# Output projection of a second batch as a stage of the local attention's pipeline

**Profiler page.** The page is one execution under the profiler, slowest core; times in us unless marked ns, Lnnn a source line. Parts: engine busy times, 40 slices in busy tenths (PEclk is TensorE's granted clock), DMA queues, the critical chain, the costliest instruction groups (busy, mean ns, idle before and its releaser), DMA issues. The chain is left out here.

```text
span 1158.6 us, 23134 instructions
## 1 busy us (share of the span) xinstructions
PE 1078.5 (93%) x8352; PEld 662.9 (57%) x8352; DVE 900.7 (78%) x1584; ACT 637.3 (55%) x1000; POOL 721.6 (62%) x526
## 2 busy tenths in 40 slices
PE   6784799999999999999999999779999898999988
PEld 4552445555554555455455546637777695777678
DVE  6995768777877788777887765669988589888867
ACT  3442365666566566666656654046666455666554
POOL 3662266667666666766666675699986337666526
PEclk9996799999999999999999999979999999999999
DMA  8899421524315143252333200201111100111111
GB/s 257 280 276 343 91 65 38 119 51 105 69 44 120 38 91 75 65 114 44 79 79 74 47 12 20 92 9 31 33 37 37 26 2 19 32 32 33 33 26 36
DMA packets 83457, 89.03 MB, mean 77 GB/s; under 512 B 32740, under 2 KB 66064, under 8 KB 83344
## 3 DMA queue, kind: packets, MB, share of 16 engines
q1 hardware_dynamic: 83344, 87.55, 29.9%
HBM read 53.57 MB, written 24.25 MB: 67 GB/s over the span
## 5 line engine op out<-in xcount | busy, mean ns | idle before, releaser
L825 DVE CUSTOM_DVE_ANT_0 junk<-psum,alibi 128x1024 bf16<-128x1024 f32 x256 | 312.6, 1221 | 135.2 <-PE psum L892 126.3
L797 ACT ACTIVATE E<-psum,keybias_sb 128x1024 f32<-128x1024 f32 x256 | 275.0, 1113 | 178.9 <-PE psum L916 165.6
L734 POOL TENSOR_TENSOR xpos_sb<-xpos_sb,E 128x1024 f32<-128x1024 f32 x96 | 231.3, 2410 | 127.8 <-ACT E L797 123.3
L928 PE MATMUL psum<-E,V 128*64 128x512 f32 x1024 | 247.9, 605 | 0.0
L892 PE MATMUL psum<-KH,QH 64*128 64x512 f32 x512 | 121.2, 469 | 15.8 <-DVE M L825 8.2
L928 PEld LDWEIGHTS psum<-E,V 128*64 128x64 f32 x1024 | 62.1, 136 | 117.7 <-issue 111.3
L738 POOL TENSOR_TENSOR xpos_sb<-xpos_sb 128x1024 f32<-128x1024 f32 x32 | 76.0, 2376 | 68.9 <-DVE xpos_sb L835 68.9
L892 PEld LDWEIGHTS psum<-KH,QH 64*128 64x128 f32 x512 | 49.7, 190 | 109.8 <-DVE M L825 93.3
L916 PE MATMUL psum<-QH,KH 64*128 64x512 f32 x512 | 102.4, 396 | 0.7 <-DVE M L825 0.7
L916 PE MATMUL psum<-QL,KH 64*128 64x512 f32 x512 | 101.5, 392 | 0.0
L916 PE MATMUL psum<-QH,KL 64*128 64x512 f32 x512 | 101.4, 392 | 0.0
(11 more groups left out here) (145 smaller groups left out, 2088.9 us busy)
## 6 DMA issues: line engine op xcount, KB each, us to landing
QH<-qa_scratch SPq DMA_DIRECT2D x64, 256.0 KB, 4.7
qa_scratch<-tH SPq DMA_DIRECT2D x8, 1024.0 KB, 5.6
qa_scratch<-tL SPq DMA_DIRECT2D x8, 1024.0 KB, 7.9
QL<-qa_scratch SPq DMA_DIRECT2D x64, 128.0 KB, 4.8
XF<-inverse_scratch SPq DMA_DIRECT2D x32, 256.0 KB, 3.5
vp_att<-v_att SPq DMA_DIRECT2D x64, 128.0 KB, 2.3
KH<-k_scratch SPq DMA_DIRECT2D x16, 256.0 KB, 4.0
KL<-k_scratch SPq DMA_DIRECT2D x16, 256.0 KB, 5.3
```

What stands on the lines that cost most here:

```text
L734: pool.tensor_tensor(sum_p[:, s, :], first, E[:, k % 4, :], ALU.add)\
L797: act.activation(E[:, k % 4, :], scores(k % 2), ACT.Exp, bias=kb).then_inc(exp_done, 1)
L825: dve.tensor_tensor_reduce(junk[:, :], banks(max_bank(i, k), 2), alibi[:, s, :], -1.0, BIG, ALU.add, ALU.min, M[:, s, k:k + 1]).then_inc(m ...
L928: last = pe.matmul(banks(6 + i % 2)[HD * ch:HD * ch + HD, :], V[:, g, k, :], E[:, k % 4, ch * 512:(ch + 1) * 512], start=(k == 0), stop=(k ...
```

**Old kernel.**

| | before |
|---|---|
| median of 3 runs | 1161.92 us |
| profiled execution, its own time | 1160.41 us |
| span of its profile | 1158.6 us |
| TensorE busy | 1078.5 us (93%) |
| VectorE busy | 900.7 us (78%) |
| ScalarE busy | 637.3 us (55%) |
| GpSimd busy | 721.6 us (62%) |
| mean granted TensorE clock | 0.975 of full |
| 772 to 810 us: GpSimd busy | 37.17 of 38.00 us |
| 772 to 810 us: TensorE busy | 35.67 of 38.00 us |
| 810 to 850 us: TensorE busy | 40.00 of 40.00 us |

**Task.**

```python
h = layernorm(x) * (1 + ca) + sa
x = x + ga * attention(h)            # 16 heads of 64, 4 KV heads, rotary, alibi, softmax, @ Wo
h = layernorm(x) * (1 + cb) + sb
x = x + gb * ffn(h)                  # two layers of:

def layer(x):
    h = shift_token(x)
    q, k, v = split(h @ wqkv)        # 8 heads of 64
    q, k = rotary_xpos(l2norm(q) * qs, l2norm(k) * ksc)
    x = x + local_attention(q, k, v) @ wo      # windows of 64 rows
    h = layernorm(shift_token(x)) * lg + lb
    a, g = split(h @ w1 + b1)
    return x + (a * gelu(g)) @ w2 + b2
```

**Patch.** The middle block is taken apart. The projection of tiles 8 to 15 and the residuals of tiles 4 to 15 become stages of the last block's pipeline, ahead of the local attention's: tiles 8, 9 and 10 in step 0, then one per step to step 5; the residuals of 4 to 7 in step 0 before those. They use three banks of PSUM (2, 5, 6) in place of four. The inverse deviations are taken in batches of 4, 4, 3 and 5 tiles: the first at the end of the heads' block, the others in steps 1, 4 and 7. The mask and the scale rows are loaded at the start of the heads' block, the two tables at its end. The first layer's table is scaled in two operations of four tiles each: the first at the end of the heads' block on GpSimd, the second in step 1. The three narrowing copies stand in a small block of their own between the heads' block and the pipeline. `OT` is split into one buffer for each batch, and `y_o`, `bn_o` and `OT1` live to the end. The local attention's first scores and first V projection wait for the last residual. What the diff below leaves out renames `OT` where the heads write and divide it, and drops the semaphore `narrowed`.

```diff
@@ -546,15 +546,20 @@
         mask = fsb("mask_sb", [P, 2, 2 * WIN])
         scale_row = fsb("scale_row", [P, DEPTH, 2, HD])
 
-        ld_tab = whole.enter_context(nc.semaphore("ld_tab"))
+        ld_tab = [whole.enter_context(nc.semaphore(f"ld_tab{l}")) for l in range(DEPTH)]
+        tab_done = whole.enter_context(nc.semaphore("tab_done"))
         LD_TAB = 16 * 3
 
+        def load_table(sp, l):
+            sp.dma_start(xpos[:, l].rearrange("p t s q d -> p t (s q d)"),
+                         xpos_d.rearrange("(t p) s x -> p t (s x)", p=P)).then_inc(ld_tab[l], 16)
+
         def scale_tables(pool, l, a, b):
 
             tables = xpos[:, l, a:b].rearrange("p t s q d -> p (t s) (q d)")
-            pool.wait_ge(ld_tab, LD_TAB * (l + 1))
+            pool.wait_ge(ld_tab[l], LD_TAB)
             scales = scale_row[:, l].rearrange("p q d -> p (q d)")[:, None, :].to_broadcast([P, 2 * (b - a), 2 * HD])
-            pool.tensor_tensor(tables, tables, scales, ALU.mult)
+            pool.tensor_tensor(tables, tables, scales, ALU.mult).then_inc(tab_done, 1)
 
         mid = ExitStack()
 
@@ -565,24 +570,23 @@
             whole.enter_context(nc.semaphore(name)) for name in
             ("xf_done_o", "res_step", "rstd_done_o", "eps_done_o", "mod_step_o"))
         sb = sb_in(mid)
-        OT = sb("OT", [P, B, PAIRS, TB, P])
-
-
-        y = far[:, 0:2 * D].rearrange("p (s d) -> p s d", d=D)
-        bn = sb("bn_o", [P, 2, 6])
-        proj_done, ld_mask = (mid.enter_context(nc.semaphore(name)) for name in ("proj_done", "ld_mask"))
+        y = fsb("y_o", [P, 2, D])
+        bn = fsb("bn_o", [P, 2, 6])
+        OT1 = fsb("OT1", [P, PAIRS, TB, P])
+        OT = [sb("OT0", [P, PAIRS, TB, P]), OT1]
+        proj_done, ld_mask = (whole.enter_context(nc.semaphore(name)) for name in ("proj_done", "ld_mask"))
 
         EARLY = 4
 
         def projected(t):
 
-            bank, n = (t // 4, t % 4) if t < TB else (2 + t % 4, (t - TB) // 4)
+            bank, n = (t // 4, t % 4) if t < TB else ((2, 5, 6)[(t - TB) % 3], (t - TB) // 3)
             return banks(bank)[:, n * D:(n + 1) * D]
 
         def project_out(pe, t):
-            need(pe, res_step, 4 * (t - 4) + 1 if t >= TB + 4 else 0)
+            need(pe, res_step, 4 * (t - 3) + 1 if t >= TB + 3 else 0)
             for j in range(PAIRS):
-                last = pe.matmul(projected(t), OT[:, t // TB, j, t % TB, :], wo_sb[:, j, :],
+                last = pe.matmul(projected(t), OT[t // TB][:, j, t % TB, :], wo_sb[:, j, :],
                                  start=(j == 0), stop=(j == PAIRS - 1))
             last.then_inc(proj_done, 1)
 
@@ -598,16 +602,19 @@
             dve.wait_ge(res_step, 4 * t + 3)
             dve.bn_aggr(mv[:, t, :], bn[:, s, :]).then_inc(res_step, 1)
 
-        def second_rstd(pool, t):
-            need(pool, res_step, 4 * t + 4)
-            pool.tensor_scalar(var_eps[:, t, :], mv[:, t, 1:2], EPS, None, ALU.add).then_inc(eps_done, 1)
-            need(pool, eps_done, t + 1)
-            need(pool, rstd_done, t)
-            pool.tensor_tensor(rstd[:, t, :], var_eps[:, t, :], minus_half[:, 0:1], ALU.pow).then_inc(rstd_done, 1)
+        RSTD_BATCHES = ((0, EARLY), (EARLY, TB), (TB, 11), (11, T))
+
+        def second_rstd(pool, n):
+            a, b = RSTD_BATCHES[n]
+            need(pool, res_step, 4 * b)
+            pool.tensor_scalar(var_eps[:, a:b, 0], mv[:, a:b, 1], EPS, None, ALU.add).then_inc(eps_done, 1)
+            need(pool, eps_done, n + 1)
+            pool.tensor_tensor(rstd[:, a:b, 0], var_eps[:, a:b, 0], minus_half[:, 0:b - a], ALU.pow)\
+                .then_inc(rstd_done, 1)
 
         def modulate_out(pool, t):
             s = t % 2
-            need(pool, rstd_done, t + 1)
+            need(pool, rstd_done, 1 + [n for n, (a, b) in enumerate(RSTD_BATCHES) if a <= t < b][0])
             need(pool, xf_done, t - 1)
             pool.tensor_scalar(xn[:, s, :], X[:, t, :], mv[:, t, 0:1], rstd[:, t, :], ALU.subtract, ALU.mult)\
                 .then_inc(mod_step, 1)
@@ -700,6 +707,10 @@
                     for i in range(1, 3):
                         load_qa(sp, i, i)
                     load_m(0, 0)
+                    sp.dma_start(mask[:, :, :], mask_d[:, 0:2, :]).then_inc(ld_mask, 16)
+                    for l in range(DEPTH):
+                        sp.dma_start(scale_row[:, l, 0, :], f_qs[l].partition_broadcast(P)).then_inc(ld_tab[l], 16)
+                        sp.dma_start(scale_row[:, l, 1, :], f_ks[l].partition_broadcast(P)).then_inc(ld_tab[l], 16)
 
                     def head(i):
                         need(sp, qk_done, TB * i)
@@ -720,6 +731,10 @@
                     for i in range(HEADS):
                         head(i)
                     spread_inverse(HEADS - 1, (HEADS - 1) % 2)
+                    for l in range(DEPTH):
+                        sp.wait_ge(den_mm, HEADS)
+                        sp.wait_ge(sum_p_done, NP * HEADS)
+                        load_table(sp, l)
 
                 @block.gpsimd
                 def _(pool):
@@ -745,8 +760,8 @@
                     need_landed(pool, 1)
                     for i in range(HEADS):
                         head(i)
-                    for t in range(EARLY):
-                        second_rstd(pool, t)
+                    scale_tables(pool, 0, 0, TB // 2)
+                    second_rstd(pool, 0)
 
                 @block.scalar
                 def _(act):
...
@@ -988,37 +1003,6 @@
         early_sems.remove(loaded_late)
         nc.clear_and_free_semaphores(early_sems)
 
-        with nc.Block() as block:
-            @block.sync
-            def _(sp):
-                sp.dma_start(mask[:, :, :], mask_d[:, 0:2, :]).then_inc(ld_mask, 16)
-                for l in range(DEPTH):
-                    sp.dma_start(scale_row[:, l, 0, :], f_qs[l].partition_broadcast(P)).then_inc(ld_tab, 16)
-                    sp.dma_start(scale_row[:, l, 1, :], f_ks[l].partition_broadcast(P)).then_inc(ld_tab, 16)
-                    sp.dma_start(xpos[:, l].rearrange("p t s q d -> p t (s q d)"),
-                                 xpos_d.rearrange("(t p) s x -> p t (s x)", p=P)).then_inc(ld_tab, 16)
-                    if l == 0:
-
-                        sp.wait_ge(ld_tab, LD_TAB)
-                sp.wait_ge(ld_mask, 16)
-
-            @block.gpsimd
-            def _(pool):
-                for t in range(EARLY, T):
-                    second_rstd(pool, t)
-
-                    if T - TB <= t < T:
-                        scale_tables(pool, 0, t - TB, t - TB + 1)
-
-            @block.tensor
-            def _(pe):
-                for t in range(TB, T):
-                    project_out(pe, t)
-
-            @block.vector
-            def _(dve):
-                for t in range(EARLY, T):
-                    residual(dve, t)
         mid.close()
         ahead.close()
 
@@ -1045,8 +1029,48 @@
         def modulation(pool):
             return [(lambda t, s: shifted_out(pool, t), 1), (lambda t, s: modulate_out(pool, t), 0)]
 
-        parts = [({"gpsimd": modulation}, 0)]
-        before = {"xf_done": xf_done}
+
+        C_STEPS = ((8, 9, 10), (11,), (12,), (13,), (14,), (15,))
+
+        def project_late(pe):
+            def late_tiles(t, s):
+                for c in C_STEPS[t] if t < len(C_STEPS) else ():
+                    project_out(pe, c)
+
+            return [(late_tiles, 0)]
+
+        def residual_late(dve):
+            def late_tiles(t, s):
+                if t == 0:
+                    for c in range(EARLY, TB):
+                        residual(dve, c)
+                for c in C_STEPS[t] if t < len(C_STEPS) else ():
+                    residual(dve, c)
+
+            return [(late_tiles, 0)]
+
+        def rstd_late(pool):
+            def late_batches(t, s):
+                if t == 1:
+                    second_rstd(pool, 1)
+                    scale_tables(pool, 0, TB // 2, TB)
+                if t == 4:
+                    second_rstd(pool, 2)
+                if t == 7:
+                    second_rstd(pool, 3)
+
+            return [(late_batches, 0)]
+
+        with nc.Block() as block:
+            @block.vector
+            def _(dve):
+                dve.wait_ge(ld_mask, 16)
+                dve.tensor_copy(mask_b[:, :, :], mask[:, :, :])
+                dve.tensor_copy(ident_b[:, :], ident[:, :])
+                dve.tensor_copy(ident_r[:, :], ident[:, :])
+
+        parts = [({"gpsimd": modulation}, 0), ({"tensor": project_late, "vector": residual_late, "gpsimd": rstd_late}, 0)]
+        before = {"xf_done": xf_done, "tab_done": tab_done, "res_step": res_step}
         for l in range(DEPTH):
             att_sems, attention = local_attention(l, psum, sb, new_sem, dict(before), XF, XA, XS, ident, minus_half,
                                                   fw_qkv, fw_o, xpos[:, l], mask, mask_b, ident_b, ident_r)
...
@@ -1276,9 +1299,6 @@
                 dve.memset(XS[0:1, b * TB, :], 0.0)
```

(14 more changed lines are left out.)

**Forecast.** The prediction took the pipeline as bound by its stages from the first rotary product, with Pool pacing early steps; 3.2 + 1.5 - 1.2 gave some 3.5 us saved, so 1158.4 us, range 1154.0 to 1163.5.

**Effect.** Run time stayed within half a per cent, down by 0.28%.

| | before | after |
|---|---|---|
| median | 1162.02 us (7 runs, 1161.27 to 1163.04) | 1158.84 us (7 runs, 1157.01 to 1160.03) |
| ratio, 95% interval | | 0.9972 [0.9961, 0.9982] |
| profiled execution, its own time | 1160.41 us | 1160.03 us |
| span of its profile | 1158.6 us | 1158.2 us |
| GpSimd busy | 721.6 us | 712.5 us |

The kernel became faster by 3.2 us, 0.28%. The profiled execution after is the slowest of its seven, and its span is only 0.4 us shorter than the one before; so the lead is followed through the trace and not read from the two spans.

A forecast was written before the change was run, and what follows sets the result against it.

The forecast's parts named there:

- the pipeline starts near 739 us: After the heads' block: table scaling, deviations, barriers and copies follow the table at about 733.3; start near 739, not 751.3.
- the first rotary product comes at 753.7, 3.2 us earlier: Pipeline start: tiles 8 to 12 end near 750.5, then first transpose, tile 13 and first products; product at 753.7, not 756.9.
- TensorE would be at half its clock after the pause, for about 5 us: Pipeline start: TensorE, idle since 730.2, runs its first 5 us at half clock, 3.6 us a tile.
- the two bad cases: Pipeline start: 1.2 GHz through tiles 8 to 13, or both tables at 739; product past 760, kernel near 1166 us; slower 0.18.
- a denser start spares part of the second slow stretch: Early pipeline, 763 to 772 us: a denser start should spare part of TensorE's second slow stretch, 1.5 us.
- 1.5 us for that stretch: Early pipeline, 763 to 772 us: gain counted in the sum for sparing part of the second slow stretch, 1.5 us.
- the last batch of deviations costs GpSimd 1.2 us: Early pipeline steps, paced by Pool (GpSimd): the last batch of deviations adds about 1.2 us, counted against the gain.
- is carried to the end: From the first rotary product on: the pipeline is bound by its stages, so that product's gain or loss reaches the end.
- the removal of the middle block: Between heads and pipeline: block of 730.5 to 751.0 goes; eight projection tiles and twelve residuals move into the pipeline's first steps.
- the wait for the table and the scaling in the heads' block: End of the heads' block: table issued near 725.6, 7.7 us to first scaling, about 733.3; scaling four tiles about 2.6 us.
- The total, 3.5 us saved: Whole kernel: the forecast's sum, 3.2 + 1.5 - 1.2, some 3.5 us saved.

**Why the change saved 3.2 us.**

The kernel went from 1162.02 to 1158.84 us, ratio 0.9972 [0.9961, 0.9982]. The main cause is that the inverse deviations are taken in batches. In the kernel before, GpSimd was the last engine to leave the middle block, 4.7 us after VectorE's last residual (751.0 against 746.3 us), because eight single deviations of two small operations each stood between the scalings of the table. The end of that block in the kernel before:

```profile
746.14 0.18 DVE L599 BATCH_NORM_AGGREGATE mv_o<-bn_o 128x2 f32<-128x6 f32 x1
...
750.26 0.72 POOL L557 TENSOR_TENSOR xpos_sb<-xpos_sb,scale_row 128x256 f32<-128x256 f32 x1
...
751.35 0.82 POOL L612 TENSOR_SCALAR xn_o<-X,mv_o,rstd_o 128x128 f32<-128x128 f32 x1 [0.36 <-POOLq L991]
```

The kernel before with nothing but the deviations in batches took 0.9969 [0.9958, 0.9980] of the time, which the noise doesn't tell from the whole change, and its GpSimd left the block at 748.2. (The traces part the two: at the end of the first attention it is 2.7 us ahead of the kernel before, and the changed kernel 3.9.) The other way round, the changed kernel with one deviation per tile was slower than the kernel before (1.0024 [1.0015, 1.0034]). There the middle block is gone, and the single deviations cost elsewhere: those at the end of the heads' block hold its end back, with a first product 3.1 us ahead in place of 5.8, and the eight late ones stand in pipeline steps that GpSimd paces and cost 1.1 us each.

Moving the projection and the residuals into the pipeline, together with the earlier load of the tables, has a gain of its own, and the change gives it back. With the first half table scaled in the pipeline's step 0, and not at the end of the heads' block, the changed kernel took 0.9942 [0.9929, 0.9954]; that is 0.27% below the batches alone, and the intervals don't touch. As the change has it, GpSimd waits for the table until 733.0 us and holds all engines until 736.6, though the division was done at 731.6, and TensorE stands for 7.0 us and comes back at half its clock. Taking that wait and the scaling out of the heads' block is worth 3.8 us by the medians (1158.84 against 1155.01), and 3.5 by the ratios to the kernel before.

Point by point:

- The prediction said that the pipeline starts near 739 us and the first rotary product comes at 753.7, 3.2 us earlier. It came at 752.04, with the heads' part 1.0 us late: a lead of 5.8. The term was sized too small. The start was 738.2 (737.2 without the late heads), since the table took 6.5 us from its issue to the first scaling and not 7.7, and its scaling 2.34 and not 2.6; and the five tiles took 10.61 us where 11.5 were counted.
- It said that TensorE would be at half its clock after the pause, for about 5 us. The granted clock was 0.50 at 736 to 740 us, 0.70 at 740 to 742 and 1.00 from 742, so about 3 us. This size differs between executions: in the changed kernel without its two late batches of deviations, with the same start, it was about 6 us, and the five tiles took 12.04. Neither of the two bad cases that it named came: the clock was back within the five tiles, and the first table had landed by 733.0 us.
- It said that a denser start spares part of the second slow stretch of 763 to 772 us. All of it went: the granted clock is 1.00 from 742 us to the end of the stretch. The Trainium skill ("TensorE: Matmul & The Clock Gate", What's actually happening) says that a gate holds the array's clock down unless activity releases it; the trace agrees, at 0.50 after the pause and at 1.00 once the late projections fill the start. With the first half table scaled in step 0 the stretch was slow again (0.50 at 764 to 768 us), so a dense start doesn't secure it.
- It counted 1.5 us for that stretch. This term failed: the stretch is paced by GpSimd, and the slower clock costs it nothing. In the kernel before, from one tile's inverse norms to the next, with the clock at its lower level between them:

```profile
764.65 2.93 POOL L1193 TENSOR_TENSOR rinv_att<-ss_up_att,minus_half 128x16 f32<-128x16 f32 x1
773.08 2.93 POOL L1193 TENSOR_TENSOR rinv_att<-ss_up_att,minus_half 128x16 f32<-128x16 f32 x1
```

```profile
768.00:770.00 2.00, 2.00 (x4) 0.40 (x2) 2.00 (x2) 0.00 (x0) 2.00 (x2) 0.50 0.00 0
```

  That step is 8.43 us, and the same step of the changed kernel, at the full clock, is 8.42 (760.54 to 768.96). Only between the first product and the first inverse norms did the full clock bring something, about 0.5 us (7.3 us without the late batches, 7.8 before).
- It said that the last batch of deviations costs GpSimd 1.2 us. That batch cost 1.7 (a step of 10.17 us in place of 8.45), and the batch of three tiles in step 4, which cost 1.2 more, was left out of the sum.
- The step that failed outright: what the first product gains "is carried to the end". Of 5.8 us, 5.1 were left at the first inverse norms, 3.3 at tile 3's and 3.9 at the end of the first attention. The difference is, about, the two batches (1.2 and 1.7 us) less the 0.5 us of the clock and 0.6 us that the later steps, which TensorE paces, gave back. In the profiled execution 2.5 us more went in two falls of the clock.
- It gave the gain to the removal of the middle block and overlooked that the batches alone, with the block kept, bring as much. It did price the wait for the table and the scaling in the heads' block, but as part of a sum, and not as the one piece that was better left elsewhere.
- The total, 3.5 us saved for 3.2 measured, was near by luck: a lead sized too small and a gain from the clock that wasn't there met losses that were not counted.

What stays open: whether the earlier load of the tables and the two operations are worth anything. With them added to the batches, the middle block kept, the ratio was 0.9982 [0.9973, 0.9991] against 0.9969 [0.9958, 0.9980] without; the intervals overlap, and in both kernels GpSimd left the block equally late after the heads. What the two late batches cost at the end is open too: without them the median was 0.6 us lower, within the noise, while the trace showed 2.9 us less in their two steps. And no run takes both the late batches and the wait for the table out of the changed kernel.

**What to carry to other kernels.**

At a barrier between blocks, look for the engine that leaves last and what it does in those last microseconds: here it was not the engine with the large matmuls but GpSimd with operations on one column each, and putting them together was worth as much as the whole change; the restructuring without it made the kernel slower (ratio 1.0024). When work is moved ahead of a barrier, ask whether it waits for something that lands after everybody else is done; the same work one step behind the barrier made the kernel 3.8 us faster. And a lead at the start of a pipeline is kept only as far as the slowest engine of each later stage lets it through.

**What the runs showed of the hardware.**

- The power of GpSimd on 128 partitions took 0.57 us on one column, 0.88 on three, 1.03 on four, 1.20 on five and 2.93 on sixteen: about 0.16 us a column ((2.93 - 0.57) / 15) on a start of 0.41. Batching saves the start and the gap to the next operation.
- TensorE's clock falls at different places in executions of the same code. In the window of 20 to 40 us, which no kernel here changes, the granted clock was 0.96 before, 0.89 in the changed kernel, and 0.91, 0.91, 0.95, 1.00 and 1.00 in the five others. The heads' part ends over a range of 1.2 us, latest where this clock was lowest, and two falls late in the changed kernel's profile cost 0.9 and 1.6 us. With the batches alone one such fall cost 1.0 us (0.51 at 962 to 964 us), with the first half table in the pipeline one of two cost 1.7 (0.50 at 914 to 916 us). Differences of 1 or 2 us can't be read from two spans.
- A short VectorE operation can be stretched while GpSimd runs a long one with two operands in SBUF. In the changed kernel's timeline of VectorE:

```profile
745.54 0.29 DVE L599 TENSOR_TENSOR X<-X,y_o 128x128 f32<-128x128 f32 x1
...
746.59 1.62 DVE L599 TENSOR_TENSOR X<-X,y_o 128x128 f32<-128x128 f32 x1
```

  The second ran beside GpSimd's scaling (745.71 to 748.06) and ended 0.15 us after it. A statistics operation with one operand, beside the same scaling, took its usual 0.29 us (at 745.87). The Trainium skill ("GPSIMD Engine Reference", Specifications) says that GpSimd shares its SBUF interfaces with VectorE, with contention for VectorE instructions that have two SBUF inputs; the trace agrees, with 1.62 us for 0.29.
